# Order of work inside four middle stages of an eight-stage network kernel

### What is the reference?

```python
x = x + jnp.tanh(g_xattn[0]) * _L0_xattn_ref(_layernorm(x, axis=-1), ctx_4096, ...)  # 32 heads of 128
x = x + jnp.tanh(g_ffn[0]) * _L0_ffn_ref(_layernorm(x, axis=-1), ...)     # experts, top 2 of 4, rank 16
x = x + jnp.tanh(g_xattn[1]) * _L1_xattn_ref(_layernorm(x, axis=-1), ctx_4096, ...)  # one head of 512
x = x + jnp.tanh(g_ffn[1]) * _L1_ffn_ref(_layernorm(x, axis=-1), ...)     # dense + 4 experts, rank 8
x = x + jnp.tanh(g_xattn[2]) * _L2_xattn_ref(_layernorm(x, axis=-1), ctx_4096, ctx_4096, ...)  # 32 heads of 16
x = x + jnp.tanh(g_ffn[2]) * _L2_ffn_ref(_layernorm(x, axis=-1), ...)     # quantized: norm, linear, gelu, linear
x = x + jnp.tanh(g_xattn[3]) * _L3_xattn_ref(_layernorm(x, axis=-1), ctx_4096, ctx_4096, ...)  # 8 heads, linear attention
x = x + jnp.tanh(g_ffn[3]) * _L3_ffn_ref(_layernorm(x, axis=-1), ...)     # gated, 512 -> 1792 -> 512
```

### Which lines change?

In the experts, ScalarE normalizes a pair for "A" one step later, after the next pair's transposed tiles, and copies the middle result and the probabilities ahead of the filling work; VectorE takes the moments of "A" at the end of the step, and GpSimd subtracts the low parts of the context rows before the normalization factors. In the attention of 32 heads, VectorE forms the low part of the heads before the sum of the exponentials. In the quantized stage the second product of a pair is put one step later, the queues of all four engines are reordered, and VectorE instead of ScalarE scales the diagonals. In the last attention ScalarE copies the keys of parts 0 and 3 before the exponential that stood in front of them.

```diff
@@ -1043,9 +1043,9 @@
                     add_f(2 * w_)
                     add_f(2 * w_ + 1)
                 if now:
-                    factor("A", u)
                     rows_low(2 * u)
                     rows_low(2 * u + 1)
+                    factor("A", u)
                 if u in (1, 2):
                     for c in (2 * u - 2, 2 * u - 1):
                         pool.wait_ge(dense_high, c + 1)
@@ -1338,6 +1338,9 @@
                     exponent(w_, ex1, shifted1, exp1, 1.0)
                 if now:
                     turned0(u)
+                if 0 <= v < U:
+                    normalized("A", v)
+                if now:
                     first_rows0(u)
                 if 0 <= w_ < U:
                     mid1_out(w_)
@@ -1350,9 +1353,9 @@
                     out1(2 * w_ + 1)
                 if 0 <= v < U:
                     turned_a(v)
-                fill(fill_first.get(u, []))
                 if now:
                     mid0_out(u)
+                fill(fill_first.get(u, []))
                 if u + 1 < U:
                     normalized("0", u + 1)
                 if 0 <= v < U:
@@ -1361,11 +1364,9 @@
                     turned_f(p)
                 if now:
                     rows_high(u)
-                fill(fill_last.get(u, []))
-                if now:
-                    normalized("A", u)
                 if 0 <= v < U:
                     probs_high(v)
+                fill(fill_last.get(u, []))
                 if u in (1, 2):
                     act.wait_ge(f1_in, 48)
                     for c in (2 * u - 2, 2 * u - 1):
@@ -1597,15 +1598,14 @@
                     add("o0", 4, u)
                 if 0 <= v < U:
                     softmax_front(v)
-                if now:
-                    moments("A", u)
-                if 0 <= v < U:
                     softmax_back(v)
                 if 0 <= p < U:
                     turned_f_low(p)
-                fill(fill_last.get(u, []))
                 if 0 <= v < U:
                     probs_low(v)
+                fill(fill_last.get(u, []))
+                if now:
+                    moments("A", u)
                 if u == 1:
                     down1_parts()
                 if u == 2:
@@ -2166,14 +2166,14 @@
             for s in range(STEPS2):
                 if s < B:
                     shift(s)
+                if s % 2 == 0 and 4 <= s < B + 4:
+                    heads_low((s - 4) // 2)
                 if 1 <= s <= B:
                     total(s - 1)
                 for t in turns.get(s - 1, ()):
                     turned_low(t)
                 if project.get(s - 1, "-")[0] == "v":
                     values_out(project[s - 1])
-                if s % 2 == 0 and 4 <= s < B + 4:
-                    heads_low((s - 4) // 2)
                 for t in turns.get(s + 1, ()):
                     normalized(t)
                 if s - 1 in out_tile:
@@ -2340,13 +2340,12 @@
             for u in range(1, U + 3):
                 if u == 3:
                     pool.wait_ge(row_ready, 4)
-                if 3 <= u:
-                    scale_second(2 * u - 6)
-                    scale_second(2 * u - 5)
                 if u <= U:
                     for k in range(2):
                         bias_first(2 * u - 2 + k)
                 if 3 <= u:
+                    scale_second(2 * u - 6)
+                    scale_second(2 * u - 5)
                     add(2 * u - 6)
                     add(2 * u - 5)
                 if u == U:
@@ -2410,16 +2409,14 @@
                 turn_weights(i)
             pe.wait_ge(row_ready, 1)
             row(row_ps[0], w_s, KC)
-            for u in range(1, U + 2):
+            for u in range(1, U + 3):
                 if u == 3:
                     pe.wait_ge(row_ready, 4)
                     start.pe(pe, row_ps)
-                for i, v in ((0, u), (1, u - 2)):
+                for step, i, v in ((turn, 0, u), (product, 1, u - 3), (turn, 1, u - 2), (product, 0, u)):
                     if 0 <= v < U:
                         for t in (2 * v, 2 * v + 1):
-                            turn(i, t)
-                        for t in (2 * v, 2 * v + 1):
-                            product(i, t)
+                            step(i, t)
 
         @block.scalar
         def _(act):
@@ -2434,13 +2431,6 @@
                 nc.scalar.activation(tile, tile, ACT.Copy, bias=ROUND, scale=inv[i][:, t % 2:t % 2 + 1])\
                     .then_inc(rounded[i], 1)
 
-            def scale_diagonal(t):
-                act.wait_ge(inv_done[1], t // 2 + 1)
-                if t >= 2:
-                    act.wait_ge(o_full[1], t - 1)
-                nc.scalar.activation(diag[t % 2][:], env.ident[:], ACT.Copy, scale=inv[1][:, t % 2:t % 2 + 1])\
-                    .then_inc(diag_ready, 1)
-
             def turned(i, t):
                 act.wait_ge(t_full[i], t + 1)
                 if t >= 2:
@@ -2461,29 +2451,33 @@
 
             for i in range(KC):
                 weights(i)
-            for u in range(U + 3):
+            for t in range(2):
+                rounding(0, t)
+            for t in range(2):
+                turned(0, t)
+            for i in range(KC, 2 * KC):
+                weights(i)
+            for t in range(2, 4):
+                rounding(0, t)
+            for u in range(1, U + 3):
                 if u < U:
                     for t in (2 * u, 2 * u + 1):
-                        rounding(0, t)
+                        turned(0, t)
+                if 2 <= u < U + 2:
+                    for t in (2 * u - 4, 2 * u - 3):
+                        rounding(1, t)
                 if u >= 3:
                     for t in (2 * u - 6, 2 * u - 5):
                         second(t)
-                if u < U:
-                    for t in (2 * u, 2 * u + 1):
-                        turned(0, t)
-                if u == 0:
-                    for i in range(KC, 2 * KC):
-                        weights(i)
-                if 1 <= u <= U:
+                if 2 <= u < U + 2:
+                    for t in (2 * u - 4, 2 * u - 3):
+                        turned(1, t)
+                if u <= U:
                     for t in (2 * u - 2, 2 * u - 1):
                         gelu(t)
-                if 2 <= u < U + 2:
-                    for t in (2 * u - 4, 2 * u - 3):
-                        rounding(1, t)
-                    for t in (2 * u - 4, 2 * u - 3):
-                        scale_diagonal(t)
-                    for t in (2 * u - 4, 2 * u - 3):
-                        turned(1, t)
+                if u + 1 < U:
+                    for t in (2 * u + 2, 2 * u + 3):
+                        rounding(0, t)
 
         @block.vector
         def _(dve):
@@ -2528,6 +2522,13 @@
                     dve.wait_ge(second_out, 2 * u - 2)
                 scales(1, u)
 
+            def scale_diagonals(u):
+                if u:
+                    dve.wait_ge(o_full[1], 2 * u)
+                for t in (2 * u, 2 * u + 1):
+                    nc.vector.tensor_scalar(diag[t % 2][:], env.ident[:], inv[1][:, t % 2:t % 2 + 1], None, ALU.mult)\
+                        .then_inc(diag_ready, 1)
+
             front(0)
             dve.wait_ge(row_full, 1)
             nc.vector.tensor_copy(w_srow[:, 0, :], row_ps[0][:]).then_inc(row_ready, 1)
@@ -2539,17 +2540,18 @@
             nc.vector.tensor_scalar(w_srow[:, 1, :], row_ps[0][:], env.tg[:, 6:7], None, ALU.mult)\
                 .then_inc(row_ready, 2)
             dve.wait_ge(row_ready, 4)
-            for u in range(1, U + 2):
-                if 2 <= u < U:
-                    front(u)
+            for u in range(1, U + 3):
+                if 2 <= u < U + 2:
+                    middle(u - 2)
                 if u <= U:
                     first(u - 1)
-                if u >= 2:
-                    middle(u - 2)
                 if u == 4:
                     start.dve(dve, row_ps)
-
-
+                if u + 1 < U:
+                    front(u + 1)
+                if 2 <= u < U + 2:
+                    dve.wait_ge(inv_done[1], u - 1)
+                    scale_diagonals(u - 2)
 
 
 def attention3_phase(nc, env, d, start):
@@ -2892,10 +2894,11 @@
 
             for T in range(NT + 3):
                 A, Bq, C, E = T < NT, 1 <= T <= NT, 2 <= T < NT + 2, T >= 3
+                if Bq:
+                    keys_out(T - 1, 0)
                 if C:
                     queries(T - 2, 3)
                 if Bq:
-                    keys_out(T - 1, 0)
                     keys_out(T - 1, 1)
                 if E:
                     output(T - 3)
@@ -2909,8 +2912,8 @@
                 if A:
                     keys(T, 1)
                 if Bq:
+                    keys_out(T - 1, 3)
                     queries(T - 1, 1)
-                    keys_out(T - 1, 3)
                 if C:
                     queries_out(T - 2, 1)
                 if A:
```

### What did one profiled run look like?

One profiled execution on the slowest core, in us unless ns is written; L12 is line 12 of the kernel. 1 busy time (PEld: TensorE's weight loads), 2 busy tenths in 40 slices (PEclk: granted clock), 3 DMA queues, 4 the chain that ended last, 5 costly groups with the idle time before them and its releaser, 6 DMA issues. The chain is left out here.

```text
span 2606.9 us, 42675 instructions
## 1 busy us (share of the span) xinstructions
PE 2328.9 (89%) x16496; PEld 1264.7 (49%) x16496; DVE 1853.8 (71%) x3026; ACT 1309.3 (50%) x2539; POOL 1113.3 (43%) x914
## 2 busy tenths in 40 slices
PE   5899999999999999789877997759898896899999
PEld 3455655555555555345444544324444444334444
DVE  6667676777676766567658996648888884887765
ACT  5444444444444444245533454547767673456665
POOL 5323242323242421122335442554665653466665
PEclk8899999999999999899988998879999998899999
DMA  5010101010101000200010001010000000210000
GB/s 196 15 41 1 42 1 42 1 42 2 42 1 42 1 33 1 68 25 17 9 64 9 5 1 31 1 47 17 17 25 17 17 13 2 85 61 17 17 17 17
DMA packets 27545, 71.92 MB, mean 28 GB/s; under 512 B 3218, under 2 KB 12050, under 8 KB 25548
## 3 DMA queue, kind: packets, MB, share of 16 engines
q1 hardware_dynamic: 27340, 69.14, 7.5%
HBM read 63.89 MB, written 4.19 MB: 26 GB/s over the span
## 5 line engine op out<-in xcount | busy, mean ns | idle before, releaser
L456 PE MATMUL a_ring<-a_w,a_ot 128*128 128x512 bf16 x1536 | 343.9, 381 | 0.0
L380 PE MATMUL a_ring<-x_high,a_w 128*128 128x512 bf16 x1024 | 317.4, 382 | 0.0
L3217 PE MATMUL f_ring<-f_xt,f_wgu 128*128 128x512 bf16 x896 | 234.5, 384 | 1.6 <-DVE f_part L3380 0.6
L3380 DVE SCALAR_TENSOR_TENSOR f_part<-f_ring,f_s_cols,f_part 128x512 f32<-128x512 f32 x224 | 167.9, 750 | 91.9 <-ACT f_part L3290 87.7
L300 POOL TENSOR_TENSOR a_q_r<-a_q_se,a_minus_half 128x16 f32<-128x16 f32 x32 | 92.8, 2901 | 326.2 <-DVE a_q_se L721 326.2
L456 PEld LDWEIGHTS a_ring<-a_w,a_ot 128*128 128x128 bf16 x1536 | 145.9, 98 | 174.5 <-issue 9.1
L3290 ACT ACTIVATE f_part<-f_ring,f_s_cols 128x512 f32<-128x512 f32 x224 | 153.3, 686 | 120.5 <-PE f_ring L3217 120.5
L3154 POOL TENSOR_TENSOR f_part<-f_part 128x512 f32<-128x512 f32 x112 | 159.6, 1425 | 120.4 <-DVE f_part L3380 120.4
L380 PE MATMUL a_ring<-x_low,a_w 128*128 128x512 bf16 x512 | 195.3, 381 | 0.0
L543 ACT ACTIVATE a_sc<-a_sc 128x1024 f32<-128x1024 f32 x32 | 33.8, 1057 | 317.3 <-DVE a_sc L666 317.3
L3230 PE MATMUL f_out<-f_wd,f_h 128*128 128x512 bf16 x672 | 181.6, 381 | 3.2 <-POOL f_h L3159 3.2
(11 more groups left out here) (390 smaller groups left out, 5537.1 us busy)
## 6 DMA issues: line engine op xcount, KB each, us to landing
staged<-in_w SPq DMA_DIRECT2D x7, 2560.0 KB, 8.9
staged<-in_f_w SPq DMA_DIRECT2D x14, 768.0 KB, 4.1
x_res<-in_x SPq DMA_DIRECT2D x4, 1024.0 KB, 13.5
e_c_f<-in_ctx SPq DMA_DIRECT2D x8, 512.0 KB, 3.6
last_rows_f<-in_ctx SPq DMA_DIRECT2D x16, 256.0 KB, 2.9
last_ct<-in_ctxT SPq DMA_DIRECT2D x16, 256.0 KB, 2.7
out_x<-x_res SPq DMA_DIRECT2D x16, 256.0 KB, 2.0
a_w<-in_ctxT SPq DMA_DIRECT2D x3, 1024.0 KB, 12.8
```

What stands on the lines that cost most here:

```text
L380: last = nc.tensor.matmul(out[:], wg[a][:, cols:cols + HD0], env.xt[b][:, c, (k % NS) * W:(k % NS + 1) * W], start=(c == 0 and i == 0), st ...
L456: last = nc.tensor.matmul(out[:], ot[a][:, h, t * P:(t + 1) * P], wg[b][:, WO0 + h * D:WO0 + (h + 1) * D], start=(h == 0 and i == 0), stop ...
L3217: last = nc.tensor.matmul(bank(key)[:], wgu[:, c, i, k * P:(k + 1) * P], xt[p][:, n % 2, k, :], start=(p == 0), stop=(p == 1))
L3380: nc.vector.scalar_tensor_tensor(acc, bank(key)[:], s_cols[:, s % C3, i, k:k + 1], acc, ALU.mult, ALU.add).then_inc(dve_out, 1)
```

### What were the times without the change?

| | us |
|---|---|
| median of 3 runs | 2603.06 (2601.56 to 2605.46) |
| the profiled execution, its own time | 2608.64 |
| span of its profile | 2606.9 |
| PE busy | 2328.9 (89%) |
| DVE busy | 1853.8 (71%) |
| ACT busy | 1309.3 (50%) |
| POOL busy | 1113.3 (43%) |

### What was predicted before the run?

TensorE, busy for 89% of the span, was taken to stand still in the four touched stages because other engines reach its operand late in fixed order. Savings of 20 + 17 + 3 + 5 = 45 us gave 2558 us, between 2537 and 2586 us.

### Did it help?

Faster: a run takes 1.5% less time than it did.

The changed kernel takes 2563.72 us (2561.97 to 2567.83, 4 runs) against 2602.31 us before in the same comparison: 38.6 us less, a ratio of 0.985 with the interval 0.9835 to 0.9864. The prediction was 2558 us within 2537 to 2586 us. The profiled execution took 2563.48 us, with a span of 2561.7 us.

The account below looks back on a forecast made before the run.

Parts of the forecast that it names:

- 20 for the last attention: Last attention: key copies go ahead of waiting query exponentials, into ScalarE's idle time; 20 of TensorE's 36.2 us of waits counted.
- 17 for the quantized stage: Quantized stage: chain spread over more steps would take off 24 us; uneven steps and the end give some back, 17 counted.
- 3 for the attention of 32 heads: Attention of 32 heads: low parts go ahead of the sum, against 9.1 us of waits; 3 us counted, the sum coming later.
- 5 for the experts: Experts: probabilities no longer behind next moments (6.4 us of waits), ScalarE not waiting for normalization before their copy; 5 us counted.
- The strongest case against it: Last attention, experts: later operations become VectorE waits, 1 us per step (16 and 8); quantized pipeline breaks even; slower: chance 0.04.
- 2615 us: Whole kernel: approximate time if the new VectorE waits come and the quantized pipeline only breaks even on filling and emptying.
- VectorE becomes the next limit of that stage: Last attention: VectorE, busy 285.54 of 345 us, becomes the next limit, so 20 of 36.2 us are counted.
- the fullest engine sets the pace: Quantized stage: with the chain spread over more steps, TensorE, 57.02 of 81 us busy, sets the pace; 24 us off.
- one more step of second products at the end: Quantized stage, end: this added step, with uneven steps, gives back some of the 24 us, leaving 17.
- the step forecast: Attention of 32 heads: placing the heads' low parts ahead of the sum was to act against 9.1 us of TensorE waits.

### Why was the prediction right or wrong?

The kernel went from 2602.31 to 2563.72 us, 38.6 us, where 45 us had been forecast as 20 for the last attention, 17 for the quantized stage, 3 for the attention of 32 heads and 5 for the experts. The parts tried alone took off 21.4 us (last attention), 8.6 us (quantized stage) and 6.1 us (the other two together), 36.1 in sum, so they add up nearly to the whole. Most of the 6.4 us by which the forecast was too large lies in the quantized stage.

**The main cause is that ScalarE copies transposed keys before exponentials that are not ready yet.** With these two moved calls alone the kernel took 2580.35 us, against 2601.71 us. The prediction had read this mechanism from TensorE's 36.2 us of waits for the copies and ScalarE's idle time ahead of the exponentials. Both changed as said: the waits for copies went under 1 us, ScalarE's waits for VectorE's shifted queries from 95.4 to 54.6 us. The size was right too, 20 forecast against 21.4 us in the time and 23.0 us in the stage's length (492.9 to 469.9 us). The strongest case against it, that delayed exponentials would cost VectorE 1 us of new waits in each of 16 steps, did not come: its wait for them grew from 3.8 to 4.9 us over the whole stage. (Its 2615 us does not follow from its own terms: 16 and 8 us on 2603 are 2627.)

**The reason given for getting 20 and not 36 us was wrong.** The prediction said that VectorE becomes the next limit of that stage. In the row that it read this from, TensorE itself was fuller (306.05 of 345 us, VectorE 285.54), and in the steady part of the changed kernel TensorE is busy for 229.76 of 242 us and VectorE for 210.33. What came back are mainly two waits of TensorE: 9.5 us for a bank that VectorE's last scaling of the tile (`a_vec`) had not yet read, since that call stands late in VectorE's own order, and 4.2 us more for the squares. With the copy of the first key part moved alone, the stage took 474.9 us and TensorE's other wait for copies stayed at 18.6 us; moving the second copy as well took off 7.4 us, not 18.6, and the 9.6 us for `a_vec` appeared at the same transposition. So the 20 was right by luck. What returned stands in VectorE's order; that an earlier place for the scaling would give it back was not tried, and in the steady part TensorE had only 12.2 of 242 us left to gain.

**The quantized stage: right sign, wrong mechanism, 17 us forecast and 11.0 us in its length (8.6 us in the time when it was changed alone).** The failed step is that "the fullest engine sets the pace", with busy times of the old order: TensorE 57.02 of 81 us, VectorE only 39.80. In the new order VectorE is full, 35.92 of 36.7 us in three middle steps (a step runs from one pair's first output on VectorE to the next pair's), against 28.06 of 38.5 us before, and those steps shrank by 1.8 us. The busy time of an engine is not a constant that a new order may be filled up with: the order decides which instructions meet. VectorE's normalization of the next pair now runs more often beside GpSimd's additions and scalings (its two operations took 12.5 us in the three steps before and 17.7 us after), and one operation of 128x512 with two inputs in SBUF takes 1503 or 1632 ns in the mean when it overlaps with GpSimd and 742 to 746 ns when it does not. With GpSimd's scaling and addition cut to one column, the middle steps fell from 12.0 to 12.5 us to 9.2 to 9.5 us and VectorE's second normalization from 1187 to 742 ns; the first, which still met the bias addition, stayed at 1314 ns. Over the three steps VectorE's busy time fell by 8.5 us (35.92 to 27.39) and the steps by 8.3 us (36.7 to 28.4). This rests on the runs, with one reserve: the smaller GpSimd work also shortens the end of that stage by itself.

The Trainium skill, page "SBUF — State Buffer", section "Who interferes with whom", states that a VectorE instruction with two SBUF inputs contends with a GpSimd instruction that reads SBUF, and one with at most one SBUF input outside the two-port modes does not. The trace agrees: the normalization's operations are lengthened as just said, and the outputs of the first layer, which read one operand from PSUM, took 742 ns beside GpSimd and 747 ns without it. The diagonals, with one SBUF tensor as input, are lengthened too (280 ns without GpSimd, 860 ns in the mean beside it); which mode they run in no run here shows.

**The diagonals were moved to the wrong engine.** The prediction named the move and gave it no price. VectorE spends 7.3 us on them in the stage where ScalarE spent 5.4 us, and with them put back on ScalarE in the changed kernel the stage took 111.6 us instead of 116.2. The whole kernel then took 2558.34 us, a difference from 2563.72 us that is not clear of the intervals. ScalarE, 22.00 us busy of 36.7, had the room.

**The end of the pipeline was read the wrong way round.** The prediction had one more step of second products at the end give time back. Measured, the time from the last pair's first output to the next stage fell from 30.7 to 22.5 us and the last step from 13.5 to 9.7 us: 12 us with that stage alone changed, more than the stage's whole gain, while the first two steps lost 2.9 us. (In other executions with this stage as before, the last step took 11.2 us and the end 31.7 to 31.9 us.) GpSimd is busy for 20.6 of those last 22.5 us, against 20.9 of 30.7 us before, so the end is now nearly as short as GpSimd's own work in it; with two of its operations cut to one column it took 15.4 us.

**Attention of 32 heads and experts.** The first gained 3 to 6 us by its length, with 3 forecast, but not by the step forecast: the wait of 9.1 us for the heads' low parts went, and other waits took its place (the sum is about 43 us before and after). The gain lies in TensorE's busy time: with the change it is 212.0 us, and in three runs without it 217.0 us for the same matmuls (216.4 us in the profile of the kernel before). At one place the vanished wait is seen to do it: behind it the clock had fallen to 0.51 and an output projection took 4.22 us; without it the clock stayed at 1.00 and the projection took 2.54 us. That accounts for 1.7 of some 5 us; the other places were not traced one by one. The size was right by luck. For the experts 5 us were forecast from a wait for probabilities of 6.4 us. That wait fell to 3.2 us, but at the same line the wait for the middle result grew from 0.9 to 6.0 us, and the stage took 240.6 to 241.3 us with the change and 240.7 to 244.9 us without it, so no gain of theirs is shown. TensorE's waits there added up to 44.0 us before and 46.3 us after: what one wait lost, others took.

### What carries over to other kernels?

A queue that works in order should hold what is ready ahead of what is not: look for an instruction that another engine waits for, standing behind one that itself waits, and move it if its operand is there by then. Before counting on a step as long as the fullest engine, ask which instructions of VectorE and GpSimd will run side by side in the new order, since busy times measured apart do not hold together. When small work is moved to relieve an engine, read both engines in the steady part after the move, not over the whole stage. And where several waits of TensorE stand close together, read the granted clock behind them: spreading them can gain time though their sum stays.

### What did the hardware show that I had not expected?

VectorE operations with two SBUF inputs doubled beside GpSimd (745 to some 1500 to 1630 ns), and GpSimd's own lost far less: its scaling went from a mean of 1344 to 1456 ns and its addition from 1295 to 1344 ns between the two kernels, with about 1260 ns as the shortest. Tiny operations suffer in the same way: a VectorE scaling of 128x2 values took 1136 ns at worst, with a median of 170 ns, and a diagonal of 128x128 1297 ns at worst, with a median of 286 ns.

A wait of TensorE costs more than its length where the clock falls behind it: after a stretch with 2.14 of 6.1 us busy the granted clock was 0.51, and eleven matmuls took 4.22 us that took 2.54 us at 1.00.
